# Multi-head maxima: the half unit issued between the two score pairs of a step

**Trace summary.** One profiled execution on the slowest core, in us unless ns is written; L12 is line 12 of the kernel. 1 busy time (PEld: TensorE's weight loads), 2 busy tenths in 40 slices (PEclk: granted clock), 3 DMA queues, 4 the chain that ended last, 5 costly groups with the idle time before them and its releaser, 6 DMA issues. The chain is left out here.

```text
span 5101.9 us, 93250 instructions
## 1 busy us (share of the span) xinstructions
PE 4862.5 (95%) x36192; PEld 2002.9 (39%) x36192; DVE 3967.4 (78%) x5506; ACT 3499.9 (69%) x5402; POOL 733.6 (14%) x1256
## 2 busy tenths in 40 slices
PE   4999999999999999999999999998799999999998
PEld 2233233333323323332332333322466666666665
DVE  3988988998998898899889889995455555555554
ACT  1888888888888888888888888887344444444443
POOL 3011012111111111211111111001211011001000
PEclk7999999999999999999999999999899999999999
DMA  3001001000100100010010010000000000000001
GB/s 70 2 8 22 2 2 22 9 1 14 17 1 2 28 3 1 15 15 1 8 22 2 1 23 8 2 2 3 5 1 1 1 1 1 1 1 1 1 1 38
DMA packets 49176, 45.79 MB, mean 9 GB/s; under 512 B 13410, under 2 KB 43364, under 8 KB 48740
## 3 DMA queue, kind: packets, MB, share of 16 engines
q1 hardware_dynamic: 48740, 39.83, 4.6%
HBM read 6.17 MB, written 4.72 MB: 2 GB/s over the span
## 5 line engine op out<-in xcount | busy, mean ns | idle before, releaser
L470 ACT ACTIVATE probs<-S 128x768 f32<-128x768 f32 x3456 | 2708.4, 813 | 594.4 <-PE S L719 564.2
L555 DVE TENSOR_REDUCE max_part<-M 128x2 f32<-128x1024 f32 (+1 forms) x1728 | 2111.7, 1222 | 343.6 <-PE M L674 328.4
L729 PE MATMUL O<-probs,v 128*32 128x384 f32 x13824 | 1475.4, 499 | 0.6 <-ACT probs L470 0.5
L674 PE MATMUL M<-ks,qs 48*128 48x512 f16 (+1 forms) x5760 | 1339.4, 364 | 46.4 <-DVE max_part L555 26.9
L566 DVE TENSOR_REDUCE max_part<-M 128x1 f32<-128x512 f32 (+1 forms) x1728 | 1171.6, 678 | 0.0
L719 PE MATMUL S<-qs,ks 50*128 50x384 f16 x6912 | 931.6, 325 | 17.5 <-ACT probs L470 4.1
L1133 DVE TENSOR_REDUCE mxp<-S 128x2 f32<-128x1024 f32 (+1 forms) x432 | 400.4, 955 | 444.2 <-PE S L1295 433.9
L1314 PE MATMUL O<-prT,va 128*128 128x384 f32 x1728 | 685.7, 487 | 0.0
L674 PEld LDWEIGHTS M<-ks,qs 48*128 48x128 f16 x5760 | 346.3, 93 | 819.1 <-DVE max_part L555 493.5
L1087 ACT COPY prT<-Tb 128x384 f32<-128x384 f32 x432 | 206.3, 478 | 604.3 <-PE Tb L1303 604.0
L719 PEld LDWEIGHTS S<-qs,ks 50*128 50x128 f16 x6912 | 345.9, 94 | 421.9 <-ACT probs L470 355.8
(11 more groups left out here) (130 smaller groups left out, 2295.6 us busy)
## 6 DMA issues: line engine op xcount, KB each, us to landing
ks<-k_part SPq DMA_DIRECT2D x192, 72.0 KB, 2.6
qs<-q_part SPq DMA_DIRECT2D x192, 72.0 KB, 2.8
qs<-neg_rows SPq DMA_DIRECT2D x384, 1.5 KB
out_dram<-X SPq DMA_DIRECT2D x4, 1152.0 KB, 10.2
wqkv<-in_L_conv_Wqkv_dram SPq DMA_DIRECT2D x1, 192.0 KB
wqkv<-in_L_conv_w_qkv_dram SPq DMA_DIRECT2D x1, 192.0 KB
wo<-in_L_conv_Wo_dram SPq DMA_DIRECT2D x8, 8.0 KB
wo<-in_L_conv_w_out_dram SPq DMA_DIRECT2D x8, 8.0 KB
```

Source lines behind the costliest of these rows:

```text
L470: nc.scalar.activation(probs[:, kt % 2, 2 * hp:2 * hp + 2, :], S[:, 2 * hp:2 * hp + 2, 0:QC], ACT.Exp, scale=UNLIFT).then_inc(exp_done, 1)
L555: nc.vector.tensor_reduce(out, of, axis=AX.X, op=ALU.max).then_inc(a_done, 1)
L674: yield nc.tensor.matmul(M[:, bank, w * keys:(w + 1) * keys], qs[rows, r % 2, g, qc, pair, t * P:(t + 1) * P], ks[rows, r % 2, 2 * g + pai ...
L729: mm = nc.tensor.matmul(O[j * HCOL:(j + 1) * HCOL, 0:QC], v[:, r % 2, kt, g * HG + j, :], probs[:, kt % 2, j, :], start=(kt == 0), stop=(k ...
```

**Timings so far.**

- time, median of 3: 5101.62 us (5100.43 to 5101.71)
- the profiled execution: its time, its span: 5103.61 us, 5101.9 us
- granted TensorE clock, mean: 0.987
- busy: PE, DVE, ACT, POOL: 95%, 78%, 69%, 14%
- whole-unit reduction (L555), 1,728: 2111.7 us busy, 1222 ns each
- half-unit reduction (L566), 1,728: 1171.6 us busy, 678 ns each
- exponential (L470), 3,456: 2708.4 us busy, 813 ns each
- 600 to 3400 us: PE, DVE, ACT busy: 2729.5, 2547.6, 2315.2 us of 2800

**Computes.**

```python
def _L0_conv_ref(x, Wqkv, bqkv, Wo, bo):
    B, H, W, C = x.shape                     # 4, 48, 48, 128
    L, nh, dh = H * W, 8, C // 8
    xf = x.reshape(B, L, C)
    q, k, v = jnp.split(jnp.einsum('blc,cd->bld', xf, Wqkv) + bqkv, 3, axis=-1)
    q, k, v = (a.reshape(B, L, nh, dh) for a in (q, k, v))
    scores = jnp.einsum('bqhd,bkhd->bhqk', q, k) / jnp.sqrt(dh)
    attn = jax.nn.softmax(scores, axis=-1)
    attn_out = jnp.einsum('bhqk,bkhd->bqhd', attn, v).reshape(B, L, C)
    return (xf + jnp.einsum('blc,cd->bld', attn_out, Wo) + bo).reshape(B, H, W, C)
```

**Patch.** In TensorE's program of a multi-head step the half unit is issued after score pair 0 in place of after score pair 1. The other engines' programs, the tiles and the semaphores are as before.

```diff
                     if s < N * T:
                         max_whole(s)
                     scores(n, kt, 0)
-                    scores(n, kt, 1)
                     if s < N * T:
                         max_half(s)
+                    scores(n, kt, 1)
                     if kt:
                         weighted(n, kt - 1)
```

**After the run.** The edit hardly moved the run time (+0.49%).

| | before | after |
|---|---|---|
| median, 5 runs each | 5100.68 us | 5126.84 us (5126.15 to 5128.10) |
| ratio, 95% interval | | 1.0049 (1.0039 to 1.0060) |
| span of the profiled execution | 5101.9 us | 5125.1 us |
| mean granted TensorE clock | 0.987 | 0.987 |

The change makes the kernel 26 us slower. The last whole unit starts at 3515.5 us before and at 3538.7 us after, so the 23 us between the two spans arise in the multi-head steps.

A forecast was written before the change was run, and what follows sets the result against it. TensorE, working in order, was taken to pace mostly the steps of about 2.0 us; 0.03 us a step gave some 50 us in 1,728 steps, 20 us of it staying, so 5,080 us, range 5,040 to 5,120.

The forecast's parts named there:

- 15 steps: The steps the prediction followed: waits of about 1.0 us in all, of which about 0.4 us is recovered.
- TensorE paces the steps, and what moves is only where it can wait: Multi-head steps of about 2.0 us: TensorE, working in order, mostly paces them and does nothing new or less.
- The half unit can fill the wait of score pair 1 for the exponential: Where ScalarE is late, the half unit runs during that wait if VectorE has drained bank 2.
- The step read as gaining 0.16 us: Step at 1521.08: 0.35 us lost before; bank 2 is drained at 1521.32, so about 0.16 us are saved.
- Some 0.03 us a step is recovered, so 50 us in 1,728 steps: Multi-head steps: about 0.4 us recovered over the 15 steps followed, extended to 1,728 steps as some 50 us.
- 0.04 us in one step: Step at 1514.93: bank 2 is free only at 1515.18, so nothing is gained, perhaps 0.04 us lost.
- Part comes back in the next step, 20 us stay: Part of the 50 us returns as waits for ScalarE or VectorE in the next step; 20 us stays.
- The strongest way to end slower: TensorE stands at the half unit: Steps without a ride: TensorE waits for VectorE's half reduction, 0.1 us in a third, about 58 us; slower 0.21.
- Score pair 1 comes later, but ScalarE has pair 0 before it: Score pair 1 comes up to 0.21 us later, but ScalarE still has pair 0's exponential before it.

**Why the prediction was wrong: a gain read in 15 steps was spread over 1,728.**

The main cause of the measured outcome (5126.84 us against 5100.68, 26 us slower) is a wait that moved ahead of work. TensorE does not pass a matmul that waits: in no step does score pair 1 start over 4 ns before the half unit issued ahead of it. With the half unit between the score pairs it stands there until VectorE has reduced the half unit before out of bank 2, and score pair 1 and the weighted sum stand behind it: 127 us of such delay in 820 steps after the change, 9 us in 130 steps before. That outweighs the 82 us of delay at score pair 1 that the change removed. It is shown, not only argued: with bank 2 released about 0.3 us earlier and VectorE's work unchanged, the changed order was 49.8 us faster than the old one (5046.86 against 5096.64 us); with the release at its usual place it was 21.4 us slower (5121.59 against 5100.19 us).

Point by point:

- *TensorE paces the steps, and what moves is only where it can wait.* Right. The undisturbed way from whole unit to weighted sum went from 0.861 to 0.864 us, at most 5 us in all. In one step read from the trace after, bank 2 is released at 607.82 us and the exponential that pair 1 needs had ended at 607.68, yet the half unit's two matmuls start at 607.88 and 608.00 and those of pair 1 at 607.89 and 608.11. The Trainium skill says, in "PSUM — Partial Sum Buffer", section "Engine vs sequencer instructions", that matmuls start and complete in program order while a weight load may overlap those in flight. The trace agrees in that nothing of pair 1 started while the half unit waited. In the exact order of starts it differs, and the measurement decides: the matmul at 607.89 carries the semaphore update of pair 1, so it is the pair's second. It works on the other half of the array's rows, and starts ahead of the half unit's second and of the pair's first.
- *The half unit can fill the wait of score pair 1 for the exponential.* Right as a mechanism. With bank 2 released early, ScalarE's lateness was hidden: the weighted sum started 0.47 us after the half unit, whether pair 1 followed at once or up to 0.2 us later. The step read as gaining 0.16 us gained 0.20: from whole unit to weighted sum it fell from 1.186 to 0.986 us.
- *Some 0.03 us a step is recovered, so 50 us in 1,728 steps.* This is the step that failed: in its place 0.014 us a step was lost, 23 us in all. The sum held next to nothing for TensorE standing at the half unit (0.04 us in one step), and that came to 127 us. All 15 steps lay in two neighbouring groups that prepare the next round, whose steps are long (2.06 us on average over all such groups). The 696 steps of the other groups last 1.90 us on average; they hold 73 of the 127 us of new delay and 17.8 of the 23.2 us of loss. With the change in those groups alone the kernel lost 20.7 us; with it only in 207 steps where bank 2 is drained in time, it gained 6.9 us. Nor did the 15 steps stand for their own kind: all 1,008 steps of the preparing groups lost 5.4 us. Two of the 15, step 14 of one group and step 0 of the next, held nearly all of the gain, and these come only 112 times in 1,704 steps. The same arithmetic on the starts of all 1,704 steps of before gives a loss of about 40 to 50 us, by how soon a released unit is taken to start, and would have told the direction.
- *Part comes back in the next step, 20 us stay.* In the 15 steps nearly all came back: read as gaining 0.4 us, they gained 0.03. (Over all steps it was of the loss that a part came back, 19 us, as a shorter way from the weighted sum to the next whole unit.) The step that gained 0.20 us was followed by one that lost 0.16: TensorE reached the next half unit sooner than VectorE, whose pace the change leaves alone. The timeline after shows the pair:

```profile
1529.48 0.68 DVE L566 TENSOR_REDUCE max_part<-M 128x1 f32<-128x512 f32 x1
...
1529.93 0.34 PE L719 MATMUL S<-qs,ks 50*128 50x384 f16 x2
...
1530.22 0.39 PE L674 MATMUL M<-ks,qs 48*128 48x512 f16 x1
...
1531.28 0.68 DVE L566 TENSOR_REDUCE max_part<-M 128x1 f32<-128x512 f32 x1
...
1531.71 0.33 PE L719 MATMUL S<-qs,ks 50*128 50x384 f16 x2
...
1532.02 0.09 PEld L674 LDWEIGHTS M<-ks,qs 48*128 48x128 f16 x1 [0.43 <-DVE max_part L566]
1532.02 0.39 PE L674 MATMUL M<-ks,qs 48*128 48x512 f16 x1
```

  The half reductions end at 1530.16 and 1531.96, and each half unit starts 0.06 us later, 0.29 and 0.31 us after score pair 0 in place of 0.17.
- *The strongest way to end slower: TensorE stands at the half unit.* This is what happened. It was priced at 5,140 us, from 0.1 us in a third of the steps; the delays were 0.15 us each in 48% of them, and what they replaced was 82 us rather than the 20 set against them. The result lies 7 us above the range, which ended at 5,120.
- *Score pair 1 comes later, but ScalarE has pair 0 before it.* Right: with bank 2 released early the changed order, in which pair 1 comes later, gained 49.8 us, and ScalarE waited less for scores than in the old order (439.8 against 471.1 us between 600 and 3500 us).

What stays open is whether a second bank for the half unit would give the 50 us to the real kernel; it wasn't tried (S, M and O take four, three and one bank). To alternate between the halves of bank 2 was no way out either: the Trainium skill says, in "PSUM — Partial Sum Buffer", section "PSUM bank collisions raise a hardware error", that two engines may not access one bank on the same partitions at the same time, even at other addresses. No run here shows it.

**What to carry to other kernels.**

Before an instruction is moved ahead of another in an in-order stream, its own semaphore matters as much as the one it escapes: replay both on the starts of the old trace, for every step and not for a stretch, since here 41% of the steps held 77% of the loss. Look at how fast the other engine drains the buffer: TensorE cannot use an earlier slot that a single buffer does not open. Where only some steps have the buffer free in time, the order can be chosen step by step (6.9 us here).

**What the runs showed of the hardware that was not expected.**

To release the bank about 0.3 us earlier was worth 3.6 us in the old order and 74.7 us in the changed one (5121.59 to 5046.86), with the same work on every engine. And matmuls on different row halves of the array can start out of their order. Of score pair 1 the matmul on the row half that the half unit leaves free starts within 0.01 us of the half unit (607.88 and 607.89 us), in every second step ahead of the pair's first matmul, which follows 0.22 us later; the undisturbed step is no shorter for it (0.861 and 0.864 us).
